# GNN message passing on one core: node rows gathered and divided in five pieces, four of them on GpSimd

**Profiler page.** The page is one execution under the profiler, slowest core; times in us unless marked ns, Lnnn a source line. Parts: engine busy times, 40 slices in busy tenths (PEclk is TensorE's granted clock), DMA queues, the critical chain, the costliest instruction groups (busy, mean ns, idle before and its releaser), DMA issues. The chain is left out here.

```text
span 1480.3 us, 21354 instructions
## 1 busy us (share of the span) xinstructions
PE 1312.5 (89%) x5815; PEld 686.6 (46%) x5815; DVE 1425.8 (96%) x1367; ACT 1052.7 (71%) x2121; POOL 974.1 (66%) x1017
## 2 busy tenths in 40 slices
PE   3559999999999999999999999999999999999820
PEld 2334555554455555544554554545545545454320
DVE  8879999999999999999999999999999999999568
ACT  5147777777777777777777777777777777666354
POOL 6778888888788788888888788888887400000083
PEclk9659999999999999999999999999999999999955
DMA  2244544444444454444444454444444422222152
GB/s 57 67 106 122 137 129 133 130 133 127 130 135 140 129 133 133 131 127 130 132 140 131 132 132 133 127 130 132 139 131 134 123 94 90 89 95 78 66 150 63
DMA packets 173661, 176.64 MB, mean 119 GB/s; under 512 B 47254, under 2 KB 130677, under 8 KB 173544
## 3 DMA queue, kind: packets, MB, share of 16 engines
q1 hardware_dynamic: 142344, 158.29, 34.3%
q0 software_dynamic: 31200, 17.00, 8.4%
HBM read 86.94 MB, written 88.11 MB: 118 GB/s over the span
## 5 line engine op out<-in xcount | busy, mean ns | idle before, releaser
L580 POOL DMA_INDIRECT split<-x_parts,edge_src x784 | 849.3, 1083 | 234.2 <-issue 224.8
L962 PE MATMUL bank_sum<-em,row_onehot 128*128 128x512 f32 x1744 | 843.7, 596 | 0.8 <-ACT sum_rows L780 0.8
L1250 DVE TENSOR_TENSOR em<-bank_prod,h_rows 128x1024 f32<-128x1024 f32 x440 | 517.5, 1223 | 9.2 <-PE bank_prod L950 8.2
L962 PEld LDWEIGHTS bank_sum<-em,row_onehot 128*128 128x128 f32 x1744 | 313.0, 190 | 199.8 <-issue 162.7
L1268 DVE TENSOR_TENSOR em<-em 128x1024 f32<-128x1024 f32 x220 | 270.0, 1228 | 2.3 <-ACT em L739 2.3
L950 PE MATMUL bank_prod<-w_rows,partsT 100*128 100x512 bf16 x880 | 268.0, 386 | 2.3 <-DVE em L1250 2.3
L1293 DVE TENSOR_TENSOR em<-em,bank_max 128x2048 f32<-128x2048 f32 x110 | 252.1, 2292 | 3.6 <-ACT node_max L771 3.6
L739 ACT ACTIVATE em<-em 128x2048 f32<-128x2048 f32 x110 | 210.7, 1916 | 0.9 <-DVE em L1293 0.9
L780 ACT COPY sum_rows<-bank_sum 128x512 f32<-128x512 f32 x218 | 127.8, 586 | 105.2 <-PE bank_sum L962 105.2
L747 ACT CAST partsT<-bank_t 96x512 bf16<-96x512 f32 x220 | 117.2, 583 | 81.7 <-PE bank_t L919 81.5
L950 PEld LDWEIGHTS bank_prod<-w_rows,partsT 100*128 100x128 bf16 x880 | 79.9, 100 | 188.2 <-issue 182.0
(11 more groups left out here) (229 smaller groups left out, 1200.4 us busy)
## 6 DMA issues: line engine op xcount, KB each, us to landing
sums<-sum_rows SPq DMA_DIRECT2D x110, 512.0 KB
rec<-split_records SPq DMA_DIRECT2D x220, 144.0 KB
split_records<-split SPq DMA_DIRECT2D x97, 288.0 KB
mask<-tile_table SPq DMA_DIRECT2D x110, 192.0 KB, 3.2
split<-x_parts,edge_src POOLq DMA_INDIRECT x784
rel<-tile_table SPq DMA_DIRECT2D x110, 64.0 KB
edge_feat<-in_features SPq DMA_DIRECT2D x97, 64.0 KB
flag<-tile_table SPq DMA_DIRECT2D x110, 2.0 KB
```

Source lines behind the costliest of these rows:

```text
L580: return nc.gpsimd.indirect_dma_start(out, None, src, bass.IndirectOffsetOnAxis(idx, 0))
L962: mm = nc.tensor.matmul(sums_bank(t, g)[:, :], row_onehot[:, t % RING, g, :], em[:, t % RING, s * GROUPS + g, :, :, :].rearrange("p i m o ...
L1250: V.tensor_tensor(em[:, v, 2 * j:2 * j + 2, :, :, :].rearrange("p s i m o -> p s i (m o)"), bank_prod[j % 2][:, :, :].rearrange("p s (i x) ...
```

**Starting point.**

| what | value |
|---|---|
| time, median of 3 | 1481.37 us (1479.8 to 1481.88) |
| the profiled execution | 1482.14 us, span 1480.3 us |
| VectorE (DVE) busy | 1425.8 us, 96% |
| TensorE (PE) busy | 1312.5 us, 89% |
| ScalarE (ACT) busy | 1052.7 us, 71% |
| GpSimd (POOL) busy | 974.1 us, 66% |
| granted TensorE clock, mean | 0.955 |

**Reference program.**

```python
# 3125 nodes, 100000 edges sorted by dst, 16 features in, 16 out
w_m = (efeat @ W_msg + b_msg).reshape(E, 16, 16)
w_a = (efeat @ W_attn + b_attn).reshape(E, 16, 16)
h_src = x[src][:, :, None]
e1, e2 = w_m * h_src, w_a * h_src
ex = exp(e2 - segment_max(e2, dst)[dst])
attn = ex / segment_sum(ex, dst)[dst]
out = layernorm(x + segment_sum(e1 * attn, dst).sum(axis=1))
```

**Patch.** The nodes are dealt out in five pieces of 625 consecutive nodes (5 columns of 125) instead of in columns over all of them, so that a piece's rows are complete when the tiles up to its last node are stored. When tile 95 is stored, GpSimd gathers piece after piece (0 to 3) and divides each with its own operations: a first guess from the bits of the denominator, Newton steps, product, and a sum over the 16 inputs by halves. The rows of tiles 96 to 109 are zeroed early, since a gather names the whole of `sums`. Three groups of records are gathered as soon as the tiles up to 82 are stored, and ScalarE and TensorE take them, and the maxima, at the loop's end. The fourth group and the fifth piece follow behind the last store and go the old way (ScalarE and VectorE). The ring of stored sums has four places instead of three; buffers are laid over one another to make room.

```diff
-OUT_RING = 3
+OUT_RING = 4
+PIECES = 5
+PIECE_COLS = NODE_COLS // PIECES
+PIECE_NODES = NUM_NODES // PIECES
+EARLY = PIECES - 1
+LATE_TILE = 96
+MAGIC = float.fromhex("0x1.e24fd4p+126")
...
-        bank_t = [ps(f"bank_t{i}", [P, BOTH]) for i in range(2)]
+        bank_pair = ps("bank_pair", [P, 2, BOTH])
+        bank_t = [ps("bank_t0", [P, BOTH]), bank_pair[:, 0, :]]
...
+        group_banks = [bank_prod[1][:, 0, :], bank_prod[1][:, 1, :], bank_t[0], bank_max]
+        back_pairs = [bank_prod[0], bank_pair]
...
+        fins = [home[0:NODE_P, 0:PIECE_COLS * BOTH].rearrange("p (n k) -> p n k", n=PIECE_COLS)
+                for home in (work, split_flat, work, split_flat, em_flat)]
...
@@ sync @@
+                    if t == LATE_TILE:
+                        sp.wait_ge(late_zeroed, 16 * GROUPS * (TILES - LATE_TILE))
...
+                if t == TILES:
+                    for u in range(2):
+                        sp.wait_ge(recmax_stored[u], 16 * (TILES // 2))
+                    for a in range(4):
+                        sp.dma_start(rec_max[:, a, :], recmax_d[a * TILES:(a + 1) * TILES, :]).then_inc(recmax_landed, 16)
                 store_sums(t - 2)
+                if t == 1:
+                    sp.wait_ge(node_ready, 1)
+                    sp.dma_start(node_d.rearrange("(p j) k -> p (j k)", p=NODE_P),
+                                 node_tab[0:NODE_P, :, :].rearrange("p j k -> p (j k)")).then_inc(node_stored, 16)
+                    sp.dma_start(in_pieces(x_rows[0:NODE_P, :]), pieces(x_d)).then_inc(x_landed, 16)
+                if tile(t + LATE_TILE - 10) and t >= 10:
+                    row = (t + LATE_TILE - 10) * WIDE
+                    for g in range(GROUPS):
+                        sp.dma_start(sums_d[row + g * P:row + (g + 1) * P, :], zeros[:, :]).then_inc(late_zeroed, 16)
+                if t == 4:
+                    sp.wait_ge(node_stored, 16)
+                    with nc.allow_non_contiguous_dma(reason="60 bytes each"):
+                        sp.dma_start(node_piece[0:NODE_P, :, :].rearrange("p (c r) k -> p c (r k)", c=PIECES),
+                                     pieces(node_d)).then_inc(piece_landed, 16)
+                        sp.dma_start(piece_last[0:1, :], node_d[PIECE_NODES - 1:EARLY * PIECE_NODES:PIECE_NODES, 0:1].rearrange(
+                            "c k -> k c")).then_inc(piece_landed, 16)
...
@@ gpsimd @@
+            def step(ins):
+                steps[0] += 1
+                ins.then_inc(p_step, 1)
+                pool.wait_ge(p_step, steps[0])
+
+            def gather_piece(c):
+                for r in range(PIECE_COLS):
+                    k = PIECE_COLS * c + r
+                    gather(fins[c][:, r, :], sums_d, chunk0_of_i[0:NODE_P, k:k + 1]).then_inc(f_loaded[c], 16)
+
+            def divide_piece(c):
+
+                whole = fins[c].rearrange("p n (i m o) -> p n i m o", m=2, o=FEAT)
+                den, num = whole[:, :, :, 0, :], whole[:, :, :, 1, :]
+                shape = [NODE_P, PIECE_COLS, FEAT, FEAT]
+                pool.wait_ge(f_loaded[c], 16 * PIECE_COLS)
+                bits = fins[c].bitcast(I32).rearrange("p n (i m o) -> p n i m o", m=2, o=FEAT)[:, :, :, 0, :]
+                first = magic[0:NODE_P, :].bitcast(I32).unsqueeze(1).unsqueeze(1).to_broadcast(shape)
+                twos = two[0:NODE_P, :].unsqueeze(1).unsqueeze(1).to_broadcast(shape)
+                step(nc.gpsimd.tensor_tensor(p_guess.bitcast(I32), first, bits, ALU.subtract))
+                for newton in range(2):
+                    step(nc.gpsimd.tensor_tensor(p_other, den, p_guess, ALU.mult))
+                    step(nc.gpsimd.tensor_tensor(p_other, twos, p_other, ALU.subtract))
+                    step(nc.gpsimd.tensor_tensor(p_guess, p_guess, p_other, ALU.mult))
+                step(nc.gpsimd.tensor_tensor(p_other, den, p_guess, ALU.mult))
+                step(nc.gpsimd.tensor_tensor(p_other, twos, p_other, ALU.subtract))
+                step(nc.gpsimd.tensor_tensor(num, num, p_guess, ALU.mult))
+                step(nc.gpsimd.tensor_tensor(p_other, num, p_other, ALU.mult))
+                for half in (8, 4, 2):
+                    step(nc.gpsimd.tensor_tensor(p_other[:, :, 0:half, :], p_other[:, :, 0:half, :],
+                                                 p_other[:, :, half:2 * half, :], ALU.add))
+                nc.gpsimd.tensor_tensor(f_sum[0:NODE_P, PIECE_COLS * c:PIECE_COLS * (c + 1), :], p_other[:, :, 0, :],
+                                        p_other[:, :, 1, :], ALU.add).then_inc(p_divided, 1)
+                pool.wait_ge(p_divided, c + 1)
+
+            last_early = (3 * TILES - 1) // 4
             for u in range(OUT_RING):
-                since(pool, rows_stored[u], 16 * ((TILES - 1 - u) // OUT_RING + 1))
+                pool.wait_ge(rows_stored[u], stored(u, last_early))
             pool.wait_ge(from_ready, 1)
-            for a in range(4):
-                gather(r_rows[0:TILES, a, :], sums_d, rec_from_i[:, a:a + 1]).then_inc(r_loaded, 16)
-            for j in range(NODE_COLS):
-                gather(fin[0:NODE_P, j, :], sums_d, chunk0_i[0:NODE_P, j:j + 1]).then_inc(f_loaded[j // 5], 16)
+            pool.wait_ge(w_placed, 160)
+            for a in range(3):
+                gather(r_rows[0:TILES, a, :], sums_d[0:(last_early + 1) * WIDE, :], rec_from_i[:, a:a + 1]).then_inc(r_loaded, 16)
+            pool.wait_ge(pieces_ready, 1)
+            pool.wait_ge(records_ready, 1)
+            pool.wait_ge(late_zeroed, 16 * GROUPS * (TILES - LATE_TILE))
+            for u in range(OUT_RING):
+                pool.wait_ge(rows_stored[u], stored(u, LATE_TILE - 1))
+            for u in range(PREP_RING):
+                pool.wait_ge(split_stored[u], 16 * ((PREPS - 1 - u) // PREP_RING + 1))
+            for c in range(EARLY):
+                needs = [pool.value_load(piece_need[0:1, k, c:c + 1], min_val=16, max_val=stored(2 * k, TILES - 1))
+                         for k in range(2)]
+                for u in range(OUT_RING):
+                    pool.wait_ge(rows_stored[u], needs[u // 2])
+                pool.sem_inc(p_go, 1)
+                gather_piece(c)
+                if c >= 1:
+                    divide_piece(c - 1)
+            divide_piece(EARLY - 1)
+            for u in range(OUT_RING):
+                pool.wait_ge(rows_stored[u], stored(u, TILES - 1))
+            gather(r_rows[0:TILES, 3, :], sums_d, rec_from_i[:, 3:4]).then_inc(r_last, 16)
+            gather_piece(EARLY)
...
@@ scalar @@
+            def flag_records(a):
+                nc.scalar.activation(r_grouped[0:TILES, a, :].rearrange("p (m i o) -> p m i o", m=2, i=FEAT),
+                                     r_rows[0:TILES, a, :].rearrange("p (i m o) -> p m i o", m=2, o=FEAT),
+                                     ACT.Copy, scale=rec_flag[:, a:a + 1]).then_inc(r_flagged, 1)
...
+                if t == TILES:
+                    act.wait_ge(rectab_landed, 48)
+                    act.wait_ge(r_loaded, 48)
+                    for u in range(2, OUT_RING):
+                        act.wait_ge(rows_stored[u], stored(u, TILES - 1))
+                    for a in range(3):
+                        flag_records(a)
+
             act.wait_ge(r_diff, 1)
             nc.scalar.activation(r_weight[:, :, :], r_shift[:, :, :], ACT.Exp).then_inc(r_exp, 1)
-            def guess_nodes(c):
-
-                act.wait_ge(f_loaded[c], 80)
-                guess = f_guesses[0:NODE_P, c % 2, :, :, :]
-                whole = fin[0:NODE_P, 5 * c:5 * c + 5, :].rearrange("p n (i m o) -> p n i m o", m=2, o=FEAT)
-                since(act, f_used, c - 1)
-                nc.scalar.activation(guess, whole[:, :, :, 0, :], ACT.Ln).then_inc(f_log, 1)
-                act.wait_ge(f_log, c + 1)
-                nc.scalar.activation(guess, guess, ACT.Exp, scale=-1.0).then_inc(f_guess, 1)
-
-            guess_nodes(0)
-            guess_nodes(1)
+            act.wait_ge(r_last, 16)
+            flag_records(3)
+            act.wait_ge(f_loaded[EARLY], 16 * PIECE_COLS)
+            guess = f_guess_sb[0:NODE_P, :, :, :]
+            nc.scalar.activation(guess, fins[EARLY].rearrange("p n (i m o) -> p n i m o", m=2, o=FEAT)[:, :, :, 0, :],
+                                 ACT.Ln).then_inc(f_log, 1)
+            act.wait_ge(f_log, 1)
+            nc.scalar.activation(guess, guess, ACT.Exp, scale=-1.0).then_inc(f_guess, 1)
             for h in range(2):
-                act.wait_ge(r_turned, 8 * h + 8)
-                nc.scalar.activation(r_guesses[h], bank_prod[h][0:TILES, :, 0:ATT].rearrange(
+                act.wait_ge(r_turned, 16)
+                nc.scalar.activation(r_guesses[h], back_pairs[h][0:TILES, :, 0:ATT].rearrange(
                     "p c (i o) -> p c i o", i=FEAT), ACT.Ln).then_inc(r_log, 1)
                 act.wait_ge(r_log, h + 1)
                 nc.scalar.activation(r_guesses[h], r_guesses[h], ACT.Exp, scale=-1.0).then_inc(r_guess, 1)
-            for c in range(2, 5):
```

(178 more changed lines are left out.)

57 lines of the change are left out of this document (17 added, 40 removed).

**Predicted.** VectorE was taken to bound the loop at about 11.9 us a tile. Minus 29 us for the shorter tail plus 55 us of waiting gave a forecast of 1506 us, range 1450 to 1530.

**After the run.** The kernel now needs 3.8% more time.

The changed kernel is slower: the ratio of its time to the time before is 1.0376, 95% interval 1.0351 to 1.0401. Its four executions took 1535.2, 1538.5, 1567.8 and 1570.4 us against 1481.34 us (median of 4) before; the ratio rests on the two shorter ones. The profiled execution (1567.8 us, span 1565.9) is one of the two longer ones: it lost some 33 us more, in an early part of the loop, as its trace shows. The other longer one has no trace and is put beside it by its time alone.

What follows compares the result with a forecast made beforehand.

Steps and rivals of the forecast that it cites:

- The shorter tail: Behind the last store: only one record gather and five node gathers remain, an end near 1451, so 29 us less.
- One GpSimd operation of 1280: GpSimd's divisions: one full-width operation on 125x1280 estimated at 2.9 us, so 35 us a piece.
- hold each other off: Loop beside the divisions: a GpSimd SBUF read and a VectorE operation reading both inputs from SBUF exclude each other.
- The size of the waiting: Last tiles, about eight: up to 10 us a tile, 80 us, of which some 55 was taken.
- part of the waiting might fall on GpSimd: Loop beside the divisions: ground for taking some 55 us of waiting instead of 80.
- The bound of its own: Loop beside the divisions: four VectorE operations a tile each wait up to one GpSimd operation, 80 us over about eight tiles.
- 6 us late even undisturbed: GpSimd's four gathers and divisions: started about 1239, they end near 1411, 6 us late, giving 1457.
- the strongest way to the other side: Loop and tail: the engines do not hinder each other, only the shorter tail counts, 1455 us; faster was given 0.38.

**Why the prediction had the way right and the size too small.**

The main cause of the slower time: GpSimd's divisions and VectorE's operations with two SBUF inputs exclude each other, and VectorE bounds the loop. With all four pieces divided on GpSimd the last 13 tiles, counted between the starts of VectorE's subtraction of the maxima in the 97th and in the 110th tile, take 233.7 us instead of 151.4, 82 more; with two pieces divided 193.0, 42 more; with none 151.3. The tail gives 30 back. In sum 82.4 - 29.9 + 3.4 (the loop up to the 97th tile) = 55.9, which is the difference of the spans, 1536.2 us against 1480.3. That span is of a kernel in which nothing differs from the change but the place of seven small VectorE operations.

- **The shorter tail was said to be worth 29 us.** Right: from the last tile's subtraction to the end it was 95.7 us and is 65.6 to 66.4 in every kernel that gathers four pieces early, unless GpSimd is late. With the divisions left out this is all that remains, and the kernel takes 0.982 of the time before (1454 to 1457 us in three executions of four).
- **One GpSimd operation of 1280 was put at 2.9 us.** Right: undisturbed it takes 2.9 (2.88 to 2.91). The Trainium skill, "GPSIMD Engine Reference", section 3.1, has 4497 ns for a `tensor_tensor` of 2048 elements, which by length would be an estimate of 2.8 us; the trace agrees.
- **The two engines were expected to hold each other off.** Right, and shown by more than the profile of the change: with iotas in place of the divisions, which only write, VectorE's operations stay at 1.21 us beside a GpSimd that never rests; with copies of 1.25 us, which read one input, they go to 2.27; with the divisions, at 2.9, to 3.9. The Trainium skill, "SBUF — State Buffer", section "Who interferes with whom", says that the second to start blocks until the first is done, and that a GpSimd instruction that only writes is not concerned; the trace agrees with both.
- **The size of the waiting was the step that failed.** The prediction worked out up to 10 us a tile over eight tiles, 80 us in all, then took 55 of it, on the ground that part of the waiting might fall on GpSimd. Part of the waiting does fall on GpSimd (2.9 us becomes 3.75), but that takes nothing from VectorE's: both wait, in turns. The measured term is 82.4. With it the prediction would have been 1481 - 30 + 82, or 1533, against 1535 and 1538. The bound of its own, 80 us of waiting, gave 1481 - 29 + 80 = 1532; the stated range ended at 1530, below it.
- **That the bound of 80 met the measured 82.4 so well is in part luck.** The bound had every VectorE operation with two SBUF inputs wait for a whole GpSimd operation. Of 41 such operations in the last tiles 24 did, six waited less and eleven not at all. They make 71 us; in the rest VectorE stood for other reasons, 8 us of it waiting for TensorE's products, which the prediction did not think of.
- **GpSimd was expected to be 6 us late even undisturbed.** In the changed kernel it was in time: its last division ended at 1502.8, and the first gather that needs the last store was made at 1522.2, because the loop had been stretched with it. But the term was far too small. GpSimd's first gather comes 20 us behind the start of the 97th tile's subtraction in every profiled kernel, which would be 1253 us in the kernel before and not 1239. And its work is longer: with iotas instead of the divisions, which keep nobody back, it took 195 us from its first gather on, where the last store lands 152 us behind that gather, and the tail grew by 42 us. A piece of iotas takes 38.8 us, a piece of undisturbed divisions some 36.5 (an estimate: eleven times 2.97 us with the step between, and 3.8 for the halvings and the last addition), so that without any hindering the divisions would have ended some 33 us late. That gives an estimate of 1488 us for such a kernel (1455 with the divisions left out, and 33), and not the 1455 that the prediction named as the strongest way to the other side. The fastest execution with iotas took 1508. That the wrong term did not show in the time is luck.
- **What the prediction did not think of** is that the loop ahead of the divisions could change as well. In the profiled execution of the change the 97th tile comes 39 us late, where it comes 3 late if the small block of VectorE conversions that prepares the gathers is put at tile 80 instead of tile 8. The tiles take 12.31 us there instead of 11.84, for GpSimd's old small subtractions now meet VectorE's two-input operations. Of three profiled kernels with the block at tile 8 two show this, of three with it at tile 80 none. The times say the same: with the block at tile 8, six of twelve executions (two of the change, one with the divisions left out, three with iotas) are 26 to 38 us above the fastest of their kernel; with it at tile 80, none of nine is more than 13 above. That suggests the block as the cause and does not prove it. This loss is no part of the ratio of 1.0376.

**What to carry to other kernels.**

An idle GpSimd is not free for arithmetic when VectorE is the bound and has operations with both inputs in SBUF: count those operations in the stretch, and take one whole GpSimd operation of waiting for each as the bound, as long as GpSimd has work (here 24 of 41 waited that long). GpSimd work that only writes cost the loop nothing here, but it still has to be done in time: count the whole of it against the stretch that is left, with the iotas 195 us against 152. Moving the gathers alone cost the loop nothing either and was worth 27 us. If the rows give a bound and nothing says who yields, put the bound inside the range.

**What the runs showed that was not expected.**

A loop of two engines has rhythms. In the changed kernel's profiled execution the old pair of 128-wide GpSimd subtractions, 0.44 us each before the change, lies on other VectorE operations in each tile from about the 11th until GpSimd's part of the loop is done at 1214 us. The timeline at 829 us:

```profile
829.17 0.59 POOL L654 TENSOR_TENSOR prep_buf<-prep_buf,split 128x128 f32<-128x128 f32 x1
829.39 1.45 DVE L1386 TENSOR_TENSOR em<-em 128x1024 f32<-128x1024 f32 x1
829.72 1.40 POOL L667 TENSOR_TENSOR prep_buf<-prep_buf,split 128x128 f32<-128x128 f32 x1
830.76 0.91 DVE L1401 TENSOR_TENSOR chunk_max<-max 128x512 f32<-128x512 f32 x1
```

1.21 becomes 1.45 and 0.68 becomes 0.91: 0.46 us a tile, which is 12.31 less 11.84, and GpSimd's 0.44 becomes 1.40.

The slip into it is seen at the tile of the small block. A gather of source features takes GpSimd 0.94 us, 1.97 where it meets VectorE's two-input operations (in the kernel before too, at 829 us), and here this, 6 us behind the block:

```profile
200.13 4.95 POOL L634 DMA_INDIRECT split<-x_parts,edge_src  x1 [0.30 <-issue]
200.17 1.20 DVE L1386 TENSOR_TENSOR em<-em 128x1024 f32<-128x1024 f32 x1
201.30 1.21 DVE L1393 TENSOR_TENSOR max<-em 128x1024 f32<-128x1024 f32 x1
202.44 1.21 DVE L1386 TENSOR_TENSOR em<-em 128x1024 f32<-128x1024 f32 x1
203.57 0.67 DVE L1401 TENSOR_TENSOR chunk_max<-max 128x512 f32<-128x512 f32 x1
```

The gather lasts until all four have passed (205.08 us, the last of them ended at 204.24), and VectorE's operations keep their length. It looks as if such a row of operations held off a gather too, and not only arithmetic, and as if VectorE did not wait for it. No run isolated this.

Where the tiles stretched, TensorE had less to do, and its granted clock was lower: 1.00 of the upper level, 2.4 GHz, in the loop up to the divisions, and 0.84 beside them (1292 to 1500 us), where TensorE was busy for 142 of 208 us. With the divisions left out it was busy for 146 of 152 us in the same tiles, and the clock stayed at 1.00. VectorE waited 7.3 us for TensorE's products in the changed kernel's stretch; how much of that the clock made is not shown.
